# Two tiles instead of one put into token order by one-hot products, and the last sums of the second half in another order

### Which function is being tuned?

```python
n = cond(x, language_ids)                    # adapter, layer norm, gamma, beta
logits = n @ router_w.T
top_idx, score = argmax(logits), sigmoid(max(logits))
xs = n * score
moe = sum_e onehot(top_idx)[e] * ((silu(xs @ gate[e]) * (xs @ up[e])) @ down[e])
sh = (silu(n @ shared_gate) * (n @ shared_up)) @ shared_down
out = x + moe + sh
```

### What was edited?

The last two tiles (6 and 7) are left out of the scatters, instead of tile 7 alone; each has its one-hot matrix, and the two products are accumulated in the same bank. The two scatters of zeros stand ahead of all scatters of results, where the single one stood behind the first. One of the four products of the shared expert that stood behind the expert tiles is now between the last two tiles' down projections. For the second half of the batches, VectorE first adds y_back to r_rows and then the bank with the one-hot products; the first half keeps its order. Transposed tiles use the same two banks in the main run as before.

```diff
-        LAST = main.tiles[-1]
+        LASTS = main.tiles[-2:]
...
+            def row_numbers(tile):
+                return bass.IndirectOffsetOnAxis(ap=slot_x[:, tile, H:H + 1].bitcast(U32), axis=0)
+
             def tiles_out(run):
                 for i, tile in enumerate(run.tiles):
-                    if tile == LAST:
+                    if tile in LASTS:
                         break
                     pool.wait_ge(slot_x_in[piece_of(tile)], 16)
                     pool.wait_ge(run.y_done, i + 1)
-                    nc.gpsimd.indirect_dma_start(
-                        out=y_tok,
-                        out_offset=bass.IndirectOffsetOnAxis(ap=slot_x[:, tile, H:H + 1].bitcast(U32), axis=0),
-                        in_=y[:, tile, :], in_offset=None, bounds_check=T - 1, oob_is_err=False
-                        ).then_inc(run.y_out, 16)
-                    if run is main and i == 0:
-                        pool.wait_ge(slot_x_in[piece_of(LAST)], 16)
-                        nc.gpsimd.indirect_dma_start(
-                            out=y_tok,
-                            out_offset=bass.IndirectOffsetOnAxis(ap=slot_x[:, LAST, H:H + 1].bitcast(U32), axis=0),
-                            in_=zeros[:], in_offset=None, bounds_check=T - 1, oob_is_err=False).then_inc(run.y_out, 16)
-
+                    nc.gpsimd.indirect_dma_start(out=y_tok, out_offset=row_numbers(tile), in_=y[:, tile, :], in_offset=None,
+                                                 bounds_check=T - 1, oob_is_err=False).then_inc(run.y_out, 16)
+
+            for tile in LASTS:
+                pool.wait_ge(slot_x_in[piece_of(tile)], 16)
+                nc.gpsimd.indirect_dma_start(out=y_tok, out_offset=row_numbers(tile), in_=zeros[:], in_offset=None,
+                                             bounds_check=T - 1, oob_is_err=False).then_inc(main.y_out, 16)
             tiles_out(main)
...
                     last.then_inc(run.y_ps, 1)
+                    if run is main and i == run.n - 2:
+                        shared_down(GB)
...
-            for b in range(GB, B):
+            for b in range(GB + 1, B):
                 shared_down(b)
             pe.wait_ge(main.y_done, main.n)
-            pe.wait_ge(is_token_done, B // 2)
+            pe.wait_ge(is_token_done, B)
             for b in range(B):
-                last = nc.tensor.matmul(last_place(b // GB)[:, (b % GB) * H:(b % GB + 1) * H], is_token[:, b, :], y[:, LAST, :],
-                                        start=True, stop=True)
+                for t, tile in enumerate(LASTS):
+                    last = nc.tensor.matmul(last_place(b // GB)[:, (b % GB) * H:(b % GB + 1) * H], is_token[:, t, b, :],
+                                            y[:, tile, :], start=(t == 0), stop=(t == 1))
                 if b % GB == GB - 1:
                     last.then_inc(last_ps, 1)
...
-                    if run is main and i == 4:
-                        dve.wait_ge(slot_x_in[piece_of(LAST)], 16)
-                        nc.vector.tensor_copy(last_token[:], slot_x[:, LAST, H:H + 1].bitcast(I32)).then_inc(last_token_done, 1)
-                    if run is main and 5 <= i < 5 + B // 2:
-                        at = slice((i - 5) * 2, (i - 5) * 2 + 2)
-                        dve.wait_ge(last_token_done, 1)
-                        nc.vector.tensor_scalar(is_token[:, at, :], token_at[:, at, :], last_token[:], None, ALU.is_equal
-                                                ).then_inc(is_token_done, 1)
+                    if run is main and i == 2:
+                        for t, tile in enumerate(LASTS):
+                            dve.wait_ge(slot_x_in[piece_of(tile)], 16)
+                            nc.vector.tensor_copy(last_tokens[:, t:t + 1], slot_x[:, tile, H:H + 1].bitcast(I32)
+                                                  ).then_inc(last_tokens_done, 1)
+                    if run is main and 3 <= i < 3 + B:
+                        t, j = (i - 3) // (B // 2), (i - 3) % (B // 2)
+                        dve.wait_ge(last_tokens_done, t + 1)
+                        nc.vector.tensor_scalar(is_token[:, t, 2 * j:2 * j + 2, :], token_at[:, 2 * j:2 * j + 2, :],
+                                                last_tokens[:, t:t + 1], None, ALU.is_equal).then_inc(is_token_done, 1)
...
             dve.wait_ge(r_done, B)
-            for g in range(GROUPS):
-                dve.wait_ge(last_ps, g + 1)
-                nc.vector.tensor_tensor(r_rows[:, g * GB:(g + 1) * GB, :], last_place(g).rearrange("p (b h) -> p b h", b=GB),
-                                        r_rows[:, g * GB:(g + 1) * GB, :], ALU.add).then_inc(last_added, 1)
+            dve.wait_ge(last_ps, 1)
+            nc.vector.tensor_tensor(r_rows[:, 0:GB, :], last_place(0).rearrange("p (b h) -> p b h", b=GB), r_rows[:, 0:GB, :],
+                                    ALU.add).then_inc(last_added, 1)
             with nc.vector.If(rare_in_use(nc.vector)):
                 expert_tiles(rare)
-            for i in range(RETURNS):
-                dve.wait_ge(last_added, i * GROUPS // RETURNS + 1)
+            for i in range(RETURNS // 2):
+                dve.wait_ge(last_added, 1)
                 dve.wait_ge(y_in[i], 16)
                 nc.vector.tensor_tensor(out_sb[:, batches(i), :], r_rows[:, batches(i), :], y_back[:, batches(i), :], ALU.add
                                         ).then_inc(added, 1)
+            for i in range(RETURNS // 2, RETURNS):
+                dve.wait_ge(y_in[i], 16)
+                nc.vector.tensor_tensor(r_rows[:, batches(i), :], r_rows[:, batches(i), :], y_back[:, batches(i), :], ALU.add
+                                        ).then_inc(back_added, 1)
+            for i in range(RETURNS // 2, RETURNS):
+                dve.wait_ge(last_ps, 2)
+                dve.wait_ge(back_added, i - RETURNS // 2 + 1)
+                nc.vector.tensor_tensor(out_sb[:, batches(i), :],
+                                        last_place(1).rearrange("p (b h) -> p b h", b=GB)[:, i * B // RETURNS - GB:(i + 1) * B // RETURNS - GB, :],
+                                        r_rows[:, batches(i), :], ALU.add).then_inc(added, 1)
```

More of the change, by code:

```diff
@@ L136, in adaln_moe_kernel @@
         token_at = sb("token_at", [P, B, S])
-        last_token = sb("last_token", [P, 1])
-        is_token = sb("is_token", [P, B, S])
+        last_tokens = sb("last_tokens", [P, 2])
+        is_token = sb("is_token", [P, 2, B, S])
         out_sb = sb("out_sb", [P, B, H])
@@ L165, in adaln_moe_kernel @@
         added, out_stored = sem("added"), sem("out_stored")
-        last_token_done, is_token_done = sem("last_token_done"), sem("is_token_done")
-        last_ps, last_added = sem("last_ps"), sem("last_added")
+        last_tokens_done, is_token_done = sem("last_tokens_done"), sem("is_token_done")
+        last_ps, last_added, back_added = sem("last_ps"), sem("last_added"), sem("back_added")
         sg_ps, su_ps, sg_done, hs_done = sem("sg_ps"), sem("su_ps"), sem("sg_done"), sem("hs_done")
@@ L176, in adaln_moe_kernel, with __init__ @@
         class Run:
-            def __init__(self, name, tiles):
+            def __init__(self, name, tiles, x_banks):
                 self.tiles = tiles
+                self.x_banks = x_banks
                 self.n = len(tiles)
@@ L185, in __init__ @@
                 self.y_ps, self.y_done, self.y_out = sem(f"{name}_y_ps"), sem(f"{name}_y_done"), sem(f"{name}_y_out")
-        rare = Run("rare", list(range(E + RARE, TILES)))
-        main = Run("main", [0] + list(range(E, E + RARE)) + list(range(1, E)))
+        rare = Run("rare", list(range(E + RARE, TILES)), (3, 3))
+        main = Run("main", [0] + list(range(E, E + RARE)) + list(range(1, E)), (3, 5))
         def rare_in_use(engine):
@@ L193, in rare_in_use @@
             return engine.value_load(over_size[0:1, 0:1], min_val=0, max_val=OVER) > RARE
-        LAST = main.tiles[-1]
+        LASTS = main.tiles[-2:]
         def last_place(g):
-            return bank[EX_X[g]][:, 0:GB * H]
+            return bank[main.x_banks[g]][:, 0:GB * H]
         def piece_of(j):
@@ L209, in adaln_moe_kernel @@
         SH_Y = (4, 6, 2, 7, 0, 1, 4, 7)
-        EX_X, EX_GU, EX_H, EX_Y = (3, 5), (0, 1), (4, 7), (2, 6)
+        EX_GU, EX_H, EX_Y = (0, 1), (4, 7), (2, 6)
         def pair(g, odd):
@@ L551, in turn_x @@
                     pe.wait_ge(slot_x_in[piece_of(run.tiles[i])], 16)
-                    if i >= 2:
-                        pe.wait_ge(run.exT_done, i - 1)
-                    nc.tensor.transpose(bank[EX_X[i % 2]][:, 0:P], slot_x[:, run.tiles[i], 0:H], ident[:]
+                    in_bank = 2 if run is main else 1
+                    if i >= in_bank:
+                        pe.wait_ge(run.exT_done, i - in_bank + 1)
+                    nc.tensor.transpose(bank[run.x_banks[i % 2]][:, 0:P], slot_x[:, run.tiles[i], 0:H], ident[:]
                                         ).then_inc(run.exT_ps, 1)
@@ L623, in _ @@
```

(6 more changed lines are left out.)

### Where does the old version spend its time?

How to read it: one execution, slowest core, us unless ns; L and a number is a source line. 1 busy time by engine, 2 the same in 40 slices (tenths; PEclk the granted TensorE clock), 3 DMA queues, 4 the chain that set the end, 5 groups by cost and what they waited for, 6 DMA issues and landing times.

```text
span 58.1 us, 1175 instructions
## 1 busy us (share of the span) xinstructions
PE 48.7 (84%) x313; PEld 36.8 (63%) x313; DVE 30.8 (53%) x122; ACT 22.6 (39%) x65; POOL 26.4 (45%) x53
## 2 busy tenths in 40 slices
PE   2999999999999959999949999999999969980000
PEld 0427796777575233599916666999999959960000
DVE  3343477758656899943240433466466444563640
ACT  0940309499998904401213466554333220000000
POOL 4759980000077777771000067756677777200000
PEclk9999999999999999999999999999999999999996
DMA  0679999984999999961147700120101101016274
GB/s 0 197 216 258 375 425 416 430 327 92 350 351 353 369 350 412 405 233 53 29 114 202 195 6 5 45 77 17 45 22 34 48 25 45 10 51 236 85 220 141
DMA packets 6487, 10.55 MB, mean 182 GB/s; under 512 B 895, under 2 KB 4099, under 8 KB 6481
## 3 DMA queue, kind: packets, MB, share of 16 engines
q1 hardware_dynamic: 4989, 8.90, 44.3%
q0 software_dynamic: 640, 1.06, 5.6%
q10 hardware_dynamic: 852, 0.52, 2.9%
HBM read 6.26 MB, written 4.48 MB: 185 GB/s over the span
## 4 chain that ended last, share of the span: by engine, by line
PE 44%; DMA 17%; issue 14%; POOL 11%; DVE 3%; ACT 2%; SPq 1%; DVEq 1%; POOLq 1%; ACTq 0%
DMA y_back<-y_tok 7%; POOL slots_x L393 6%; PE bank L424 6%; PE bank L565 6%; PE bank L435 5%; PE bank L483 4%; POOL y_tok L403 4%; PE bank L441 4%; DMA slots_x<-x_rows,slot 4%; PE bank L595 4%; DMA y_tok<-y,slot_x 4%; DMA slot_x<-slots_x 3%; PE bank L490 3%; PE bank L569 3%; PE bank L429 2%
## 5 line engine op out<-in xcount | busy, mean ns | idle before, releaser
L403 POOL DMA_INDIRECT y_tok<-y,slot_x x11 | 10.8, 984 | 11.2 <-DVE y L992 7.9
L393 POOL DMA_INDIRECT slots_x<-x_rows,slot x8 | 8.1, 1015 | 9.7 <-ACT x_rows L694 8.2
L490 PE MATMUL bank<-nT,sh_w 128*128 128x512 f32 (+1 forms) x18 | 8.0, 560 | 0.8 <-DVE hs L853 0.8
L569 PE MATMUL bank<-exT,ex_w 128*128 128x128 f32 x64 | 8.5, 276 | 0.0
L987 DVE TENSOR_TENSOR eh<-eg,bank 128x256 f32<-128x256 f32 x12 | 5.0, 417 | 6.5 <-ACT eg L745 6.5
L745 ACT ACTIVATE eg<-bank 128x256 f32<-128x256 f32 x12 | 4.6, 383 | 9.5 <-PE bank L569 7.2
L569 PEld LDWEIGHTS bank<-exT,ex_w 128*128 128x128 f32 x64 | 7.8, 192 | 0.0
L992 DVE COPY y<-bank 128x128 f32<-128x128 f32 x12 | 3.4, 287 | 4.2 <-PE bank L595 4.2
L595 PE MATMUL bank<-ex_w,eh 128*128 128x128 f32 x32 | 5.0, 278 | 0.5 <-DVE eh L987 0.5
L490 PEld LDWEIGHTS bank<-nT,sh_w 128*128 128x128 f32 x18 | 3.0, 190 | 3.1 <-DVE hs L853 1.8
L733 ACT ACTIVATE exT<-bank 128x128 f32<-128x128 f32 x12 | 3.3, 275 | 3.9 <-PE bank L624 2.0
(11 more groups left out here) (108 smaller groups left out, 80.5 us busy)
## 6 DMA issues: line engine op xcount, KB each, us to landing
ex_w<-in_expert_w_dram SPq DMA_DIRECT2D x8, 384.0 KB
slots_x<-empty_rows SPq DMA_DIRECT2D x1, 1935.0 KB, 9.3
slots_x<-empty_rows SPq DMA_DIRECT2D x1, 645.0 KB, 10.5
slot_x<-slots_x SPq DMA_DIRECT2D x4, 129.0 KB, 2.7
xT<-in_x_cols_dram SPq DMA_DIRECT2D x2, 256.0 KB, 3.9
x_tok<-in_x_dram SPq DMA_DIRECT2D x1, 512.0 KB, 3.5
sh_w<-in_shared_w_dram SPq DMA_DIRECT2D x1, 384.0 KB, 5.5
slot_x<-slots_x SPq DMA_DIRECT2D x4, 64.5 KB, 1.8
```

The source lines that it names most:

```text
L393: nc.gpsimd.indirect_dma_start(out=slots_x, out_offset=bass.IndirectOffsetOnAxis(ap=slot[:, b:b + 1], axis=0), in_=x_rows[:, b, :], in_off ...
L403: nc.gpsimd.indirect_dma_start(out=y_tok, out_offset=bass.IndirectOffsetOnAxis(ap=slot_x[:, tile, H:H + 1].bitcast(U32), axis=0), in_=y[:, ...
L490: last = nc.tensor.matmul(bank[SH_BANKS[k][u]][:, first * S:end * S], sh_w[:, u * FF + k * P:u * FF + (k + 1) * P], nT[:, g * GB + first:g ...
L569: last = nc.tensor.matmul(bank[EX_GU[i % 2]][:, k * P:(k + 1) * P], ex_w[:, expert[i], k * P:(k + 1) * P], exT[:, i % 2, :], start=True, s ...
```

### What were the times without the change?

| | before |
|---|---|
| time, median of 3 | 60.59 us (59.85 to 62.09) |
| the profiled execution's own time | 59.95 us |
| its span in the trace | 58.1 us |
| PE busy | 48.7 us (84%), 313 instructions |
| DVE busy | 30.8 us (53%), 122 instructions |
| ACT busy | 22.6 us (39%), 65 instructions |
| POOL busy | 26.4 us (45%), 53 instructions |
| granted TensorE clock, mean | 0.992 |

### Did it help?

Change in run time: +2.5%.

| | before | changed |
|---|---|---|
| time, median of 10 runs each | 60.16 us | 61.56 us |
| the profiled execution's own time | 59.95 us | 61.32 us |
| its span in the trace | 58.1 us | 59.6 us |

The ratio is 1.0246, with a 95% interval from 1.0193 to 1.0299: the changed kernel is slower by 1.4 us, and whether that is more than 2% the interval leaves just open. All ratios here leave out disturbed runs, so they need not be the quotient of the medians.

A forecast was written before the change was run, and what follows sets the result against it. GpSimd's twelve serial scatters, then VectorE's last sums, were taken to bound the kernel: 0.6 us later plus 0.76 us more is about 1.3 us, less 0.2 us for an earlier landing, giving 61.7 us, range 60.5 to 62.7 us.

The forecast's parts named there:

- The time and the direction: Whole kernel: 61.7 us, slower by 1.8%, range 60.5 to 62.7 us; slower by over 2% had chance 0.42.
- two terms: Twelfth scatter on GpSimd 0.6 us later, plus 0.76 us more of VectorE's sums before the last store: about 1.3 us.
- 0.2 us in case the last loaded tiles landed earlier: Taken off the sum of about 1.3 us, since the last pair of tiles may land earlier than near 34.0 us.
- A change within 2%: Whole kernel: time within 2% of before, chance 0.48; faster by over 2% had 0.10.
- The twelve scatters stay twelve, and start later: GpSimd, expert stage: still twelve scatters; first zeros at 34.9 us, twelfth at 49.3 us, 0.6 us later than now.
- The distance in the sum, 1.31 us: GpSimd's scatters into y_tok: each 0.98 us busy and about 0.33 us between, counted 11 times from 34.9 us.
- What the place of the zeros costs: GpSimd: both zeros stand first and need the last pair of tiles, there near 34.0 us; first zeros at 34.9 us.
- VectorE's two additional sums: Kernel's end: two additions of returned rows, then two of the bank, all behind the last landing, 0.76 us more.
- The 16 additional products cost nothing: TensorE: 16 more small products, 1.95 us, end near 53.6 us, before the rows come back, so cost nothing.
- The landing of the last scatter: Between the twelfth scatter and the rows' return: the prediction's sum has no term for a changed landing.
- The end behind the last sum: After VectorE's last sum: the prediction's sum has no term for a change there.

### Why was the prediction right, and which of its terms were off?

The main cause of the slower time is the new order of VectorE's last sums: two sums of the bank with the one-hot products now stand behind the sums with the last rows that are loaded back. The stretch from the last scatter's start to the last sum's end grew from 7.14 to 8.03 us, 0.89 of the 1.5 us by which the span grew. With that order alone put into the kernel of before the stretch was 7.99 us, and the time 1.0188 times before, with an interval from 1.0120 to 1.0255, though in its trace the scatters also came 0.70 us later, which the order can't explain. With the order alone taken out of the changed kernel the stretch was 7.15 us, and the time 1.0138 times before (1.0065 to 1.0210) instead of 1.0246 (1.0193 to 1.0299). VectorE was idle from 52.53 to 54.75 us, and the products of the bank's second half were done at 53.52 us, so that its sum had time before the rows came. The second cause is a gain that didn't come: sending the second-to-last tile through the products let GpSimd run without waits, but the two scatters of zeros, put in front of all results, made it start 1.24 us later than before. With the two put back behind the first result, and nothing else changed, the kernel took 1.0002 times before. Of the two repairs this one gave more, 2.4% against 1.1%, though the place of the zeros shows as only 0.35 us at most in the growth from before.

- **The time and the direction.** Forecast were 61.7 us, 60.5 to 62.7, slower; measured were 61.56 us. The growth was forecast as 1.3 us from two terms, less 0.2 us in case the last loaded tiles landed earlier, so 1.1 us; between the medians it was 1.4 us, and 1.5 us between the spans. That 61.7 us was met so closely is in part luck: it was counted from a time before of 60.59 us, and ten runs gave 60.16 us. A change within 2% had been given the larger chance, 0.48 against 0.42; the ratio came out at 1.0246.
- **The twelve scatters stay twelve, and start later.** This was right: the zeros wait for the last pair of loaded tiles, forecast to land near 34.0 us. Its last load was issued at 31.4 us and landed after 2.6 us, and not earlier, and the first scatter, forecast for 34.9 us, came at 34.83. The term was over-sized: the twelfth was forecast 0.6 us later and came 0.35 us later (49.06 against 48.71 us), 0.14 of it from loads that were issued later. The distance in the sum, 1.31 us, came from a row in front of which GpSimd had stood 0.33 us; in an unbroken queue it was 1.29 us, 11 times.
- **What the place of the zeros costs.** The prediction said only that both stand first and wait. Their place costs more against the better place than against before: with the zeros put back behind the first result's scatter the twelfth started at 47.96 us, 1.10 us sooner, and the time was 1.0002 times before. Sending a second tile through the one-hot products does take waits out of the queue; the wait for the last pair of loaded tiles, put in at the front, gave that gain back.
- **VectorE's two additional sums.** Forecast were 0.76 us, measured 0.85 us with the turned order alone added to before, and 0.88 us with it alone taken out of the changed kernel. The mechanism was right and the size a little small: in the changed kernel the two bank sums took 0.99 us instead of 0.76 and ended 0.91 us behind the sums of the rows. With the order alone in the kernel of before they ended 0.67 us behind them (57.40 against 56.73 us), and the other 0.18 us lay in loads back that landed later.
- **The 16 additional products cost nothing.** Right where it was said: they ended at 53.52 us (forecast 53.6), and the rows came at 54.75 us. It holds only as long as the rows come late. With the zeros behind the first result and the sums in the old order the rows came so early that VectorE waited for the 32 products until 52.85 us instead, and the kernel took 0.9925 times before, with an interval from 0.9821 to 1.0029.
- **The landing of the last scatter.** The sum took it as unchanged. It grew from 2.09 to 3.08 us, and the loads behind it, 3.0 to 3.8 us before, took 2.5 to 3.0 us. That the two nearly cancelled is luck: the sum came out nearly right with a term in it that wasn't. One packet of instructions, about 0.94 us long on a DMA engine, came while the scatter was in flight in the changed kernel, and during the loads in before. Sixteen small products put into TensorE's program alone moved the packet and the landing with it, from 3.08 to 2.49 us in the changed kernel and from 2.09 to 2.83 us in before.
- **The end behind the last sum.** Not forecast, a term put at nothing: 2.51 instead of 2.25 us, 0.26 us of the 1.5 by which the span grew. The slowest store landed after 2.2 us instead of 1.8.

### What carries over to other kernels?

When work is taken off the end of a serial queue, look at what the replacement waits for and where in the queue it stands: one early place that needs late data delays the whole queue, and put one place further back the same two scatters cost nothing that could be measured (1.0002 times before). At a join of two late inputs, add first the one that comes first; here the bank was there 1.2 us before the rows, and adding it last cost 0.85 us. Whether turning the order pays once the arrivals have crossed isn't shown: with the two scatters of zeros put back the bank's second half came 0.3 to 0.4 us behind the first returned rows, and the two orders measured 1.0002 and 0.9925 times before, with intervals that overlap.

### What did the runs show of the hardware?

One packet of instructions, 0.02 MB in about 0.94 us, stands among the transfers of the core's DMA engines, and a scatter that was in flight when it came landed up to 1.0 us later. In four kernels it came within 1.2 us after the last scatter's start, and that scatter landed after 3.08, 3.04, 2.83 and 2.49 us; in the four others it came about 2 us or more after that start, and the scatter took 2.09, 2.09, 2.25 and 2.27 us. There the slowest load back took 3.8 to 4.05 us, in the first four 3.0 to 3.1 us. Small products added to TensorE's program moved the packet, and the late landing with it; how the packet holds up the other transfer isn't shown. An earlier one, between 39.75 and 40.00 us in the changed kernel, stands beside a scatter that landed after 3.4 us where those around took 2.1 to 2.6. The Trainium skill's page "Runtime: NRT & Kernel Launch", section "Instruction fetch mechanics", says that an engine's instruction memory is refilled in blocks of 16 KiB by a DMA queue that its sequencer drives itself, at a cost that is mostly hidden. The trace agrees on the size, 0.02 MB in one packet, and for TensorE itself, whose 32 products ran on for 3.74 us without a gap while the packet came; for the kernel's own transfers the cost was 1.0 us in the measured landing.

A scatter on GpSimd that no such packet met landed 2.1 to 2.3 us after its start. The Trainium skill's page "DMA: Bandwidth & Descriptors", section "Anatomy of one DMA — SWDGE (gpsimd) path", states a fixed cost of about 2.0 us for such a transfer, and the trace agrees with 2.09 us.

All five kernels with 32 one-hot products showed a further packet of instructions, on another queue, between 55.25 and 57.50 us and a slowest store of 2.2 to 2.6 us; in the three with 16 products no such packet came before the span's end, and the slowest store took 1.8 to 1.9 us. That the packet is the cause wasn't tried; it is argued from the same pattern.
